# Graph network block: GpSimd waits for free ring slots once per two groups of gathers in passes 1 to 4

**Profiler page.** The page is one execution under the profiler, slowest core; times in us unless marked ns, Lnnn a source line. Parts: engine busy times, 40 slices in busy tenths (PEclk is TensorE's granted clock), DMA queues, the critical chain, the costliest instruction groups (busy, mean ns, idle before and its releaser), DMA issues. The chain is left out here.

```text
span 5506.3 us, 105325 instructions
## 1 busy us (share of the span) xinstructions
PE 4912.3 (89%) x36331; PEld 4173.7 (76%) x36331; DVE 3850.3 (70%) x14055; ACT 1687.2 (31%) x4767; POOL 3623.7 (66%) x3651
## 2 busy tenths in 40 slices
PE   5989887699997999969999799995999866999997
PEld 3878775488886888858888688884888833787875
DVE  5888888288886899939898444447888745555554
ACT  3888887111111111102222100000333312333332
POOL 6666667577776777757777677773444361777776
PEclk9999998899999999989999899997999967999998
DMA  6444445688888888887778877773999942444443
GB/s 167 145 144 141 145 142 165 216 242 244 246 243 270 243 243 240 243 292 234 229 235 234 268 216 212 212 213 107 318 311 321 301 123 77 112 113 112 113 113 99
DMA packets 665633, 1107.26 MB, mean 201 GB/s; under 512 B 120426, under 2 KB 482536, under 8 KB 662124
## 3 DMA queue, kind: packets, MB, share of 16 engines
q0 software_dynamic: 206912, 609.22, 38.8%
q1 hardware_dynamic: 458186, 491.22, 27.6%
HBM read 972.23 MB, written 129.10 MB: 200 GB/s over the span
## 5 line engine op out<-in xcount | busy, mean ns | idle before, releaser
L2308 POOL DMA_INDIRECT ring<-planes,REC x1512 | 1464.3, 968 | 600.9 <-issue 480.8
L2405 PE MATMUL PS<-HH,more 128*128 128x256 bf16 (+1 forms) x6150 | 749.3, 273 | 0.0
L2384 PE MATMUL PS<-ring,pick 128*128 128x256 f32 x2106 | 587.0, 409 | 133.9 <-DMA ring<-table,REC 59.6
L2308 POOL DMA_INDIRECT ring<-in_x,REC x555 | 536.2, 966 | 231.5 <-issue 151.9
L2405 PEld LDWEIGHTS PS<-HH,more 128*128 128x128 bf16 x6150 | 598.2, 98 | 86.8
L2308 POOL DMA_INDIRECT ring<-table,REC x498 | 478.0, 960 | 254.7 <-issue 245.3
L2381 PE MATMUL PS<-ring,pick 128*128 128x256 bf16 (+1 forms) x4536 | 598.3, 275 | 38.4 <-DMA ring<-planes,REC 35.9
L2405 PE MATMUL PS<-HH,pick 128*128 128x256 bf16 (+1 forms) x4650 | 577.4, 275 | 60.4 <-DMA pick<-dense_blocks 60.4
L2308 POOL DMA_INDIRECT more<-planes,REC x504 | 486.7, 966 | 164.4 <-issue 145.3
L2384 PEld LDWEIGHTS PS<-ring,pick 128*128 128x128 f32 x2106 | 396.4, 200 | 254.2 <-DMA ring<-table,REC 74.2
L2405 PEld LDWEIGHTS PS<-HH,pick 128*128 128x128 bf16 x4650 | 454.8, 98 | 129.7 <-DMA pick<-dense_blocks 61.5
(11 more groups left out here) (379 smaller groups left out, 9687.0 us busy)
## 6 DMA issues: line engine op xcount, KB each, us to landing
HH<-in_L_gnn_w SPq DMA_DIRECT2D x240, 512.0 KB, 5.5
more<-dense_blocks SPq DMA_DIRECT2D x418, 128.0 KB
pick<-dense_blocks SPq DMA_DIRECT2D x317, 128.0 KB
HH<-planes SPq DMA_DIRECT2D x64, 576.0 KB, 7.8
dense_blocks<-HH SPq DMA_DIRECT2D x21, 1568.0 KB, 6.2
planes<-pick SPq DMA_DIRECT2D x147, 192.0 KB
ring<-planes,REC POOLq DMA_INDIRECT x1512
table<-HN SPq DMA_DIRECT2D x147, 128.0 KB
```

The source lines that it names most:

```text
L2308: pool.indirect_dma_start(slot_row(k, slot, 0, RP if dense else D), None, planes[k] if dense else tables[k], bass.IndirectOffsetOnAxis(ap= ...
L2384: last = mm(bank(j % 2, D), slot_pick(k, slot), slot_row(k, slot, 0, D), start=c == 0, stop=c == WT - 1)
L2405: last = mm(bank(5 + n % 2, w), block, plane(m, t, w), start=t == 0 and m == 0, stop=t == NT - 1 and m == 2, skip_group_check=True)
```

**Timings so far.**

| what | value |
|---|---|
| median of 3 runs | 5511.65 us (5498.73 to 5514.18) |
| profiled execution, time | 5508.01 us |
| profiled execution, span | 5506.3 us |
| PE busy | 4912.3 us (89%) |
| DVE busy | 3850.3 us (70%) |
| POOL busy | 3623.7 us (66%) |
| passes 1 to 4 in the trace | about 1068 to 3700 us |
| mean granted TensorE clock | 0.949 |

**Reference program.**

```python
def _gin_layer(h, src, dst, W1, b1, W2, b2, eps, gamma, beta):
    agg = jax.ops.segment_sum(h[src], dst, num_segments=N_NODES)
    z = (1.0 + eps) * h + agg
    m = jax.nn.relu(z @ W1 + b1) @ W2 + b2
    return jax.nn.relu(_layer_norm(m + h, gamma, beta))
...
h = feats * jax.lax.rsqrt(deg_out)[:, None]
m = jax.ops.segment_sum(h[src], dst, num_segments=n) * jax.lax.rsqrt(deg_in)[:, None]
```

**Patch.** In passes 1 to 4 the wait before a group of gathers stands only before groups of even number, and asks for one finished group more. Before, group n waited for groups up to n-4 to be finished. After, an even n waits for groups up to n-3, and n+1 goes on without a wait. Passes 0 and 5 keep their waits. `RING` is 4; the first group of each pass has an even number.

```diff
             def gather(k, g):
                 n = group(k, g)
-                if n >= RING:
+                if k in DENSE_PASSES:
+                    if n % 2 == 0:
+                        pool.wait_ge(s_prod, n - RING + 2)
+                elif n >= RING:
                     pool.wait_ge(s_prod, n - RING + 1)
                 t = gathered(k, g)[1]
```

**After the run.** New time over old: 1.0022, so close to no change.

| | before | changed |
|---|---|---|
| median of 36 runs | 5508.24 us | 5521.09 us |
| lowest to highest | 5498.73 to 5514.90 us | 5511.03 to 5530.18 us |
| ratio of the runs | | 1.0022, 95% interval [1.0017, 1.0027] |
| profiled execution, time | 5508.01 us | 5526.1 us |
| profiled execution, span | 5506.3 us | 5524.4 us |

The change costs 12.85 us, 0.22%. The two profiled executions differ by 18.1 us; 1.6 us of that arise before the first gather of pass 1 and 3.0 us after the last product of pass 4, where nothing was changed. From the first gather of pass 1 to the last product of pass 4 the traces differ by 13.4 us. That last product ends at 3779 us in the kernel before and at 3794 us in the changed one, so a window up to 3700 us leaves out the end of pass 4.

A forecast was written before the change was run, and what follows sets the result against it. It took gathers to bound the middle of pass 1 nearly as much as TensorE. Removed waits and pass 4 gave nothing, and 3 passes x about 3 us of lost lead made 9 us: 5520 us, range 5503 to 5546.

The forecast's parts named there:

- A removed wait that was already met gives nothing back: Gathers of passes 1 to 4: removing 336 waits returns nothing, as the gap is 0.30 us with or without one.
- The lost lead comes out as delay once a pass in passes 1 to 3: Later in passes 1 to 3, where TensorE waits for gathered rows: lost lead costs about 3 us per pass.
- Pass 4 gives nothing: Pass 4, where TensorE shows no wait for gathers: the lost lead adds no time.
- It binds at the start of a pass: Start of a pass, where GpSimd fills the ring: it waits for the second finished group, about 4 us more.
- Three passes at 3 us make 9 us: Sum over passes 1 to 3: about 3 us of delay each, 9 us in all.
- The way to a faster kernel: Two-group bursts queue gathers more evenly, halving TensorE's 44.2 us of waits: about 5490 us; faster by over 0.3%, chance 0.06.
- The way to a larger loss: Short ring repeatedly stops GpSimd behind TensorE's long steps: a few tens of us; slower by over 0.3%, chance 0.34.

**Why the prediction was right.**

The main cause of the 12.85 us (5508.24 to 5521.09 us, ratio 1.0022 [1.0017, 1.0027]) is the stricter wait: an even group asks for groups up to n-3 instead of n-4, so the ring of four groups works nearly as one of three. With that wait before every group, and so without the pairing, the kernel was 9.1 us slower than before (1.0016 [1.0008, 1.0025]). In passes 2 to 4 GpSimd was on average 3.4 to 3.9 groups ahead of TensorE before, and 2.5 to 3.0 after. The lead pays at the end of passes 2 and 3: there TensorE has no dense blocks left, takes a group every 1.9 us instead of every 3.9, and catches up with gathers that come at one group in 3.75 us. GpSimd, held back earlier, is later with the last groups. The last 18 groups of pass 2 took 61.5 us before and 65.7 us after the change, those of pass 3 62.2 and 66.4 us; up to there pass 2 was no slower and pass 3 1.4 us slower. In the five kernels whose lead was one group shorter at the start of pass 3's last 18 groups, these took 66.2 to 66.4 us each, whether the stricter wait stood in the first 96 groups, in the last 72 or in all. Pass 1 pays in another way, and less clearly: GpSimd is its pace, and what it loses at the start, where its first long wait grew from 10.35 to 12.84 us, is still there before the last 18 groups (3.0 us in the changed kernel's trace, 1.0 to 4.4 us over the kernels). With the paired wait in passes 1 to 3 alone the ratio was 1.0021 [1.0011, 1.0031]; in pass 4 alone 1.0001 [0.9993, 1.0010].

Point by point:

- *A removed wait that was already met gives nothing back.* It held. The gap before a gather is 0.30 us with a wait and without, and the kernel with a wait before every group was not slower than the one with half of the waits. The Trainium skill, page "Perfetto Trace Analysis", section on the SWDGE DMA instruction, lets an instruction stand in a wait queue for its semaphores while the sequencer goes on to fetch the next; the equal gaps agree with that.
- *The lost lead comes out as delay once a pass in passes 1 to 3, where TensorE waits for gathers.* It held in passes 2 and 3, at their ends: they grew by 4.2 and 5.6 us in the changed kernel's trace. Pass 1 grew by 6.2 us, but not by this path: at its end GpSimd was two groups ahead before and after. 3.0 us of it were there before the last 18 groups, after the longer wait at the start, and 3.0 us are the last gather, whose rows landed 5.4 us after its record instead of 2.4. With the stricter wait in passes 1 to 3 alone, pass 1 grew by 0.7 us.
- *Pass 4 gives nothing, since TensorE shows no wait for gathers there.* It held: 659.6 us before and after, and 660.3 us with the wait in pass 4 alone, although its lead fell as much.
- *It binds at the start of a pass, by about 4 us.* In pass 1 this is what happens, with a smaller number: 2.5 us. For passes 2 and 3 the step is too narrow. Waits of 4.1 and 4.4 us came up at their starts, but what counted was the lead at the end. With the starts left as they were, and the paired wait only from group 96 on, the kernel still had a ratio of 1.0015 [1.0007, 1.0024], and pass 2 was 3.1 us longer. The ring is full there for most of the pass, so the lead is cut wherever the wait stands last. The start could be forgiven: with the wait in groups 0 to 95 only, pass 2 lost 0.5 us.
- *Three passes at 3 us make 9 us.* The sum was mis-sized: a third of 12.85 us is 4.3 us, a full group (3 x 1.25 = 3.75 us) and a little more, and the last 18 groups of passes 2 and 3 each grew by 4.2 us. I had discounted the group's time without a row that spoke for it. That 5520 us lies only 1.1 us from 5521.09 us is in part luck: the 9 us too few were added to a median of three runs (5511.65 us) that was 3.4 us above that of the 36 (5508.24 us).
- *The way to a faster kernel, TensorE's waits cut in half by evener bursts,* did not come: the waits of its weight loads grew from 66.1 to 79.3 us. *The way to a larger loss, a ring that stops GpSimd again and again,* did not come with this change, but stood close by: with one group of lead less again the kernel took 5685.3 us.

What stays open: whether the pairing has a small share of its own, as the interval of the changed kernel and that of the unpaired wait overlap; why the landing of pass 1's last gather took 2.3 us in one kernel and 5.4 us in another; and why the unpaired wait made pass 4 2.4 us longer in its trace. Each figure of a single pass is from one execution. The opposite test, a paired wait on a ring of five groups, which would keep the lead, was not made.

**What to carry to other kernels.**

Batching a wait on a ring means asking for more free slots at once: count what it takes from the producer's lead before counting the waits it removes, because a wait that was already met cost nothing here. The lead was worth most where the consumer speeds up, so look at the end of each stage and not at its middle, and ask whether the producer has slack to win the lead back before that. Where the producer is the pace from start to end, a wait that it takes at the start stays in the time. The price of lead is not linear: the first group cost 13 us, the second some 160 us (one run). The likely reason is that the lead then no longer covered the way from release through issue to landing; this was argued and not tested by itself.

**What was not expected of the hardware.**

The rows of a gather come long after its record on GpSimd ends. In the changed kernel's end of pass 2, the second gather into `more` ended at 2363.90 + 0.95 = 2364.85 us, and the weight load that waited for it started at 2369.45, 4.6 us later; for the third it was 2370.66 less 2366.10, again 4.6 us. I had reckoned with about 2 us. The same page and section of the Trainium skill say that the profiled end of such a DMA is the writing of its last descriptor and not the landing of the data; the trace agrees, and the 4.6 us are this kernel's number for the difference there, under a DMA share of 0.82 (2350 to 2375 us). It is not one number: for the last gather of pass 1 it was 2.4 us before and 5.4 us after the change.
